# Two phases joined into one program: the first batch of phase two runs its selection, update and second LayerNorm among the stages of phase one's last batch

## What was changed

The two blocks become one. Phase one's engine programs take a function `beside(stage, n)`, which is called after the stages of the last batch and issues pieces of phase two's batch 0: constant sums, transposes, selection, gate, hidden update, update, second LayerNorm and its transposes. Phase two's opening then starts at the query/key projection. The normalize of batch 0 moves from VectorE to GpSimd, and so do the low parts of the phase-two weights. The last two residuals are added in place, and their statistics move into the body of batch 0 of phase two. The value projections of batch 0 move from ahead of the scores to between them. The loads of `wo1` and `down1` wait for the last output projection. Buffers of phase two are laid over buffers of phase one that die earlier.

The diff, cut to its core (comments with a # at the left name the engine):

```diff
-def layer0_attention(nc, a, kept):
+def no_piece(stage, n):
+    pass
+def layer0_attention(nc, a, kept, ctx):          # no block of its own any more; returns `first`
...
-        def _(pe):
+        def tensor(pe, beside):
...
-            def body(b, first):
+            def body(b, first, beside=no_piece):
...
                 for t in range(NT):
                     key_value(b, t)
+                    beside("key", t)
...
                     project(b, n)
+                    beside("project", n)
...
             body(0, True)
-            with pe.Fori(1, B) as b:
+            with pe.Fori(1, B - 1) as b:
                 body(b, False)
+            body(B - 1, False, beside)
...
 # GpSimd, first phase
-    keep(B - 1)
...
 # VectorE, first phase
             def residual(b):
                 dve.wait_ge(y_done, H0 * (b + 1))
...
+                if isinstance(b, int) and b > 1:
+                    dve.tensor_tensor(tiles(xs, b), bank_y4, tiles(xs, b), ALU.add).then_inc(res_ready, 1)
...
-            residual(B - 1)
-            residual_stats(B - 1, range(NT))
-            residual_merge(B - 1)
+            return residual, residual_stats, residual_merge
...
 # SyncE, first phase: update constants come behind the last split of xT
+            sp.wait_ge(xT_lo_ready, KD * B)
+            for dst, name in ((kept.down0, "down0"), (kept.bo, "bo")):
+                sp.dma_start(whole(dst), a[name]).then_inc(kept.update_in, 16)
...
 # SyncE, second phase
-            for dst, name in CONSTS:
-                sp.dma_start(whole(dst), a[name]).then_inc(consts_in, 16)
+            sp.wait_ge(ones_row_ready, 1)
+            sp.wait_ge(first.q_done, H0 * B)
+            key_ones(0)
+            sp.wait_ge(first.y_done, H0 * B)
+            sp.dma_start(wo[:, :, :], a["wo1"]).then_inc(wo_in, 16)
             sp.dma_start(down1[:, :, :], a["down1"]).then_inc(down1_in, 16)
-            sp.wait_ge(ones_row_ready, 1)
-            for half_ in range(2):
-                row = ROW_TILE * half_ + ROWS_S
-                sp.dma_start(ks[row:row + 2, :, :, :]...).then_inc(k_ones_in, 16)
+            key_ones(1)
             for i in range(4):
                 load_stack(0, i)
...
 # GpSimd, second phase
+            def beside(stage, n):
+                if stage == "setup":
+                    pool.memset(half[:, :], -0.5).then_inc(half_ready, 1)
+                if stage == "start":
+                    rstd_x1(0, 2)
+                    normalize_first()
+                if stage == "keys summed":
+                    hidden_update(0)
+                    split_weights(0, 0, RAW_SPLIT, wqkv_hi, wqkv_lo)
+                if stage == "scaled" and n == 9:
+                    rstd(2, 0)
+            first.gpsimd(pool, beside)
+            pool.wait_ge(first.y_done, H0 * B)
             pool.memset(v[:, :, :, :, :], 0.0).then_inc(zeros_ready, 1)
+            keep_x2(0)
...
+            split_weights(1, RAW_SPLIT, RAW_END, win_hi, win_lo)
             hidden_update(1)
...
 # TensorE, second phase
-            for i in range(2):
-                turn_x1(0, i)
...
-            for i in range(2):
-                select(0, i)
-            pe.wait_ge(consts_in, 16 * len(CONSTS))
-            turn_hm(0)
-            for i in range(2):
-                update(0, i)
-            for i in range(2):
-                turn_x2(0, i)
+            def beside(stage, n):
+                if stage == "key":
+                    if n == 0:
+                        constant_sums()
+                    if n in (1, 2):
+                        turn_x1(0, n - 1)
+                    if n == 3:
+                        select(0, 0)
+                if stage == "query":
+                    if n == 0:
+                        select(0, 1)
+                    if n == 6:
+                        take("n")
+                    if n == 7:
+                        last_read[0] = (first.m_lo_ready, maps + 1)
+                        turn_hm(0)
+                    if n == 8:
+                        take(0)
+                    if n == 10:
+                        last_read[0] = (first.m_lo_ready, maps + 3)
+                        pe.wait_ge(kept.update_in, 32)
+                        update(0, 0)
+                    if n == 13:
+                        last_read[1] = (first.m_lo_ready, maps + 4)
+                        update(0, 1)
+                if stage == "project":
+                    if n == 3:
+                        take(0)
+                    if n == 5:
+                        take(1)
+                    if n == 11:
+                        last_read[0] = (first.m_lo_ready, maps + 7)
+                        turn_x2(0, 0)
+                    if n == 13:
+                        last_read[1] = (first.m_lo_ready, maps + 8)
+                        turn_x2(0, 1)
+            first.tensor(pe, beside)
+            pe.wait_ge(w_lo_ready, 1)
             for i in range(2):
                 query_key(0, i)
-            for i in range(2):
-                value(0, i)
             for i in range(2):
                 turn_x1(1, i)
             for i in range(2):
                 select(1, i)
...
             for h in range(FIRST_LEAD):
                 for t in range(NT):
                     score(0, h, t)
-                if h < 2:
+                if h in (0, 1):
                     query_key(0, 2 + h)
-            turn_hm(1)
-            turn_max(0, 0)
-            pe.wait_ge(k_ones_in, 32)
+                if h in (2, 3):
+                    value(0, h - 2)
+                if h == 4:
+                    turn_max(0, 0)
+                if h == 5:
+                    turn_hm(1)
+            pe.wait_ge(k_ones_in, 64)
...
 # ScalarE, second phase
+            def beside(stage, n):
+                if stage == "key":
...
+                    if n in (1, 2):
+                        x1T_out(0, n - 1)
+                    if n == 2:
+                        squares(0, range(NT))
+                if stage == "state":
+                    act.wait_ge(first.sk_ready, NT * B)
+                    act.wait_ge(first.v_ready, NT * B)
+                    split_weights(0, 0, RAW_SPLIT, wqkv_hi)
+                if stage == "query":
+                    if n == 3:
+                        gate_exp(0)
+                    if n == 7:
+                        hmT_out(0)
+                if stage == "project":
+                    if n == 10:
+                        normalize(2, 0, xf, (0, 1))
+                    if n == 11:
+                        normalize(2, 0, xf, (2, 3))
+                    if n in (13, 15):
+                        x2T_out(0, (n - 13) // 2)
...
 # VectorE, second phase
+            def beside(stage, n):
+                if stage == "start":
+                    constant_products()
...
+                if stage == "keys":
+                    projections(0, 0)
+                if stage == "query":
+                    if n == 1:
+                        projections(0, 1)
+                    if n == 2:
+                        gate_scores(0)
+                    if n == 3:
+                        gate_pick(0)
+                    if n == 11:
+                        add_update(0, 0)
+                if stage == "project":
+                    if n == 5:
+                        add_update(0, 1)
+                    if n in (6, 7):
+                        update_stats(0, (0, 1) if n == 6 else (2, 3))
+                    if n == 8:
+                        merge(2, 0)
+                    if n == 14:
+                        x2T_rest(0, 0)
+            residual, residual_stats, residual_merge = first.vector(dve, beside)
+            x2T_rest(0, 1)
...
+            residual(B - 1)
...
+            # inside body(0), by step
+                    if b == 0 and n in (5, 11):
+                        residual_stats(2 + n // 11, range(NT))
+                    if b == 0 and n in (6, 12):
+                        residual_merge(2 + n // 12)
...
 # memory: buffers of the second phase are laid over first-phase buffers that die earlier
+        with ExitStack() as room:
+            self.sk, self.v0 = sb("sk", [NT, 512], home=room), sb("v0", [NT, 512], home=room)
+        self.x2T_hi, self.x2T_lo = sb("x2T_hi", [KD, T], F32R), sb("x2T_lo", [KD, T], F32R)
+        self.qk_hi, self.qk_lo = sb("qk_hi", [2, T], F32R), sb("qk_lo", [2, T], F32R)
...
-        layer0_attention(nc, a, kept)
-        update_attention_experts(nc, a, kept, out)
+        first = layer0_attention(nc, a, kept, ctx)
+        update_attention_experts(nc, a, kept, out, first)
```

More of the change, by code:

```diff
@@ L253, in sum_keys, with body @@
                     pool.tensor_tensor(sk_sum[:, :], sk[:, 0, :] if t == 1 else sk_sum[:, :], sk[:, t, :], ALU.add).then_inc(sk_sum_step, 1)
-            def body(b, last):
+            def body(b, to_keep, beside=no_piece):
+                beside("start", 0)
                 sum_keys(b)
-                if last:
+                if to_keep:
                     keep(b - 1)
```

(159 more changed lines are left out.)

177 lines of the change are left out of this document (85 added, 92 removed).

## What the kernel has to compute

```python
x = L0_attn_hidden_states                      # (4, 512, 256)
x = _layernorm(x + _L0_attn_ref(x, ...))       # linear attention, 16 heads of 128, elu+1, 4 key/value heads
x = _layernorm(x + _L0_ffn_ref(x, ...))        # per token: pick one of 8 rank-8 updates by a gate
x = _layernorm(x + _L1_attn_ref(x, ...))       # softmax attention, 16 heads of 16
x = _layernorm(x + _L1_ffn_ref(x, ...))        # 8 experts, top 2, with low-rank part
```

```python
x_diff = x[:, None] - select_mean_diff[None, :, None]
x_diff = x_diff / norm(x_diff, axis=3)
score = (einsum('nds,bntd->bnts', select_weight, x_diff) ** 2).sum(-1)
gate = sigmoid(imp_slope * (score - imp_center))
sel_scale, sel_idx = gate.max(axis=1)[..., None], gate.argmax(axis=1)
mod_x = einsum('btdh,btd->bth', lora_update[sel_idx], x - debias_w[sel_idx])
out = (1 - sel_scale) * x + sel_scale * (bias_w[sel_idx] + einsum('btdh,bth->btd', lora_degen[sel_idx], mod_x))
```

## Where the time went without the edit

| | |
|---|---|
| time, median of three (lowest, highest) | 812.0 us (811.83, 813.79) |
| profiled execution: its own time, and its span | 811.58 us, 809.8 us |
| busy: TensorE matmul, VectorE, ScalarE, GpSimd | 710.9, 510.7, 406.2, 105.8 us |
| HBM read, written | 12.60 MB, 2.10 MB |

### Profiler output for the unedited kernel

The page is one execution under the profiler, slowest core; times in us unless marked ns, Lnnn a source line. Parts: engine busy times, 40 slices in busy tenths (PEclk is TensorE's granted clock), DMA queues, the critical chain, the costliest instruction groups (busy, mean ns, idle before and its releaser), DMA issues.

```text
span 809.8 us, 11354 instructions
## 1 busy us (share of the span) xinstructions
PE 710.9 (88%) x4028; PEld 487.4 (60%) x4028; DVE 510.7 (63%) x1131; ACT 406.2 (50%) x746; POOL 105.8 (13%) x102
## 2 busy tenths in 40 slices
PE   4799999999999999746488998999999999999864
PEld 3677987898789878635233453455555555545453
DVE  3567556655765576553475677797978777772343
ACT  3475347534743574233003774576557656567222
POOL 0302320222022203241000100010002000000000
PEclk9999999999999999956555996999999989999758
DMA  8200000010000100003530480057002730000000
GB/s 341 101 0 2 27 1 1 2 42 0 0 0 0 72 0 0 19 30 45 70 42 2 57 102 2 2 71 89 1 2 31 93 62 3 1 2 28 26 1 26
DMA packets 13588, 28.23 MB, mean 35 GB/s; under 512 B 2592, under 2 KB 3432, under 8 KB 13032
## 3 DMA queue, kind: packets, MB, share of 16 engines
q1 hardware_dynamic: 13544, 27.68, 18.3%
HBM read 12.60 MB, written 2.10 MB: 18 GB/s over the span
## 4 chain that ended last, share of the span: by engine, by line
PE 38%; DVE 11%; ACT 3%; issue 2%; DMA 2%; POOL 1%; SPq 0%; ACTq 0%; POOLq 0%; DVEq 0%
PE bank_st L1061 8%; PE bank_c L1074 6%; DVE nmax L1561 5%; PE side L1011 4%; PE side L1132 3%; PE bank_s L1042 3%; PE side L1163 2%; PE side L994 1%; DMA ks<-qk_lo 1%; PE side L1092 1%; PE side L963 1%; PE side L1025 1%; ACT xk L1298 1%; DVE ln_bn L1519 1%; PE bank_t L1116 1%
## 5 line engine op out<-in xcount | busy, mean ns | idle before, releaser
L1561 DVE TENSOR_REDUCE nmax<-bank_s 128x1 f32<-128x512 f32 x256 | 164.5, 684 | 72.8 <-PE bank_s L1042 71.9
L1342 ACT ACTIVATE shared<-bank_st 128x512 f32<-128x512 f32 x256 | 139.1, 595 | 75.3 <-PE bank_st L1061 74.4
L1042 PE MATMUL bank_s<-ks,qs 48*128 48x512 f32 x256 | 117.3, 523 | 19.5 <-DVE nmax L1561 11.7
L1061 PE MATMUL bank_st<-qs,ks 50*128 50x512 f32 x256 | 104.1, 478 | 9.0 <-ACT shared L1342 5.4
L556 DVE SCALAR_TENSOR_TENSOR sq<-bank_q,bq,eq 128x512 f32<-128x512 f32 x64 | 47.6, 743 | 49.9 <-ACT eq L456 49.9
L1061 PEld LDWEIGHTS bank_st<-qs,ks 50*128 50x128 f32 x256 | 42.1, 195 | 57.9 <-issue 31.7
L379 PE MATMUL bank_y<-m_hi,s_lo 128*128 128x256 f32 x256 | 73.4, 287 | 3.2 <-POOL s_lo L239 3.2
L1074 PE MATMUL bank_c<-shared,v 128*32 128x512 f32 x512 | 74.3, 654 | 0.9 <-ACT shared L1342 0.9
L379 PE MATMUL bank_y<-m_lo,s_hi 128*128 128x256 f32 x256 | 72.1, 282 | 0.0
L379 PE MATMUL bank_y<-m_hi,s_hi 128*128 128x256 f32 x256 | 72.1, 282 | 0.0
L1042 PEld LDWEIGHTS bank_s<-ks,qs 48*128 48x128 f32 x256 | 47.1, 207 | 39.0 <-DVE nmax L1561 29.8
(11 more groups left out here) (242 smaller groups left out, 1338.3 us busy)
## 6 DMA issues: line engine op xcount, KB each, us to landing
qs<-qk_hi SPq DMA_DIRECT2D x16, 256.0 KB, 5.4
ks<-qk_hi SPq DMA_DIRECT2D x16, 256.0 KB, 9.9
xT<-in_xT SPq DMA_DIRECT2D x4, 512.0 KB, 5.2
sq<-in_wqT SPq DMA_DIRECT2D x2, 1024.0 KB, 9.2
wo<-in_woT SPq DMA_DIRECT2D x1, 2048.0 KB, 13.4
xs<-in_x SPq DMA_DIRECT2D x1, 2048.0 KB, 18.2
qs<-qk_lo SPq DMA_DIRECT2D x8, 256.0 KB, 7.7
ks<-qk_lo SPq DMA_DIRECT2D x8, 256.0 KB, 10.6
```

The lines of the kernel that those rows point to most:

```text
L1042: pe.matmul(bank_s[u % 2][:, :], qs[part, b % 2, slot, t * P:(t + 1) * P], ks[part, b % 2, slot, :], start=True, stop=True).then_inc(s_don ...
L1061: pe.matmul(bank_st[u % 2][:, :], ks[part, b % 2, slot, kt * P:(kt + 1) * P], qs[part, b % 2, slot, :], start=True, stop=True).then_inc(st ...
L1342: act.activation(probs[:, u % SLOTS, :], bank_st[u % 2][:, :], ACT.Exp, scale=SCALE1).then_inc(p_ready, 1)
L1561: dve.tensor_reduce(nmax[:, g, t, j:j + 1], bank_s[u % 2][:, :], AX.X, ALU.max, negate=True).then_inc(max_ready, 1)
```

## On the chip

The edit saved 2.8% of the run time.

| | before | after |
|---|---|---|
| time, median (lowest, highest), four runs each | 812.89 us (811.83, 818.28) | 790.68 us (788.22, 794.88) |
| ratio of after to before | | 0.9719, 95% interval 0.9653 to 0.9785 |
| profiled execution: its time, its span | 811.58, 809.8 us | 794.88, 793.1 us |

The change makes the kernel faster by 2.8%, about 22 us. The profiled execution of after is the slowest of its four.

A forecast was written before the change was run, and what follows sets the result against it. The prediction took TensorE to bound phase one's last batch, but to be mostly idle in the 35.4 us before phase two's query/key projection. Its terms, 24.6 - 5 - 1 = 18.6, rounded to 19 us, gave 793 us, range 784 to 803.

The forecast's parts named there:

- The query/key projection starts 24.6 us earlier: Start of phase two: 35.4 us between the phases, less 6.8, 3 and 1 us of costs, leaves 24.6 us gained.
- 6.8 us of TensorE work: Last batch of phase one: TensorE work from between the phases, at full clock, lands on a saturated engine, costing 6.8 us.
- 3 us of waits: Last batch of phase one: TensorE waits in order for VectorE and ScalarE pieces, estimated at 3 us.
- 1 us of a last copy: After the last projection of phase one: one x2T remainder is left, costing about 1 us.
- What the chain holds: Between the phases: residual, statistics, normalize, transposes, selection, gate, update and LN2 all go beside the last batch; 35.4 us.
- From the projection to the first score, no net change: Phase two's opening, 19.1 us set by stack transfers: faster clock may save 2 us, weight loads take about as much.
- Value projections moved between the scores, a charge of 5 us: Scores of phase two: value projections no longer hide in the wait for the stacks, partly fill gaps, and cost 5 us.
- The 7.4 us behind the charge: Value projections between the scores: three passes of 8 matmuls at about 308 ns take 7.4 us at the high clock.
- Statistics of the last two residuals in the first body, 1 us: Early in phase two: statistics of batches 2 and 3 on VectorE cost 1 us.
- the whole gain forecast: Whole kernel: 24.6 - 5 - 1 = 18.6, rounded to 19 us faster; chance of faster 0.93.
- The danger named: Last batch: TensorE waits at bank handovers, loses 20 us more, clock drops to 0.5, about 816 us; chance of slower 0.04.

## Review

### Why the prediction was right, and which of its terms were off

The main cause: before, TensorE ended the last output projection of phase one at 337.5 us and started the query/key projection of phase two at 372.9 us, and in these 35.4 us it mostly waited for a serial chain of small steps on four engines (it was busy 12.4 us, at clock 0.60). The change puts the chain beside a batch of 79.6 us in which TensorE was busy 78.0 us and the other engines had room (VectorE 48.4 us, ScalarE 41.5 us, GpSimd 15.5 us). With all the rest of the change kept and only the chain put back behind the batch, the kernel takes 807.8 us and its phase-two bodies start at 425.3 us; with the chain beside the batch, 787.3 us and 404.8 us on the same chip. That is 20.5 us both ways. The other 5 us at that point come from the rest of the change. With the chain put back the seam is still 7.0 us shorter than before. By the traces its first transposes start 4.6 us earlier, as they no longer stand behind the last batch's residual and statistics. The hidden update on GpSimd takes 1.05 us where it took 3.76 us, as VectorE no longer makes the low parts of the weights beside it. About 2 us of this go again in the two stretches behind; no run tried either of the two causes alone.

By this the trace agrees with the Trainium skill, "Trainium Architecture — The Big Picture", section "Inside one NeuronCore": each engine has an instruction stream of its own, and they meet only at semaphores. So pieces can be laid into the streams of a running batch, but each of them also blocks what stands behind it in its stream, as the 2.8 us wait below shows.

- **The query/key projection starts 24.6 us earlier: right in sum (25.0 us), not in its parts, and the close match is luck.** The forecast took 35.4 us of seam and paid 6.8 us of TensorE work, 3 us of waits and 1 us of a last copy, 10.8 us in all. The last batch grew by 10.8 us. With one VectorE copy moved one stage earlier it grew by 5.2 us at full clock: TensorE's busy time by 5.8 us (from 78.02 to 83.81), of which 0.6 us went into time in which it had been idle. The forecast of 6.8 us came from scaling the busy time of the seam by its granted clock, which read the busy time 1.0 us too high; why wasn't tried. The remaining 5.7 us are one wait of 2.8 us, close to the 3 us forecast, and 2.9 us for a stretch at clock 0.50 behind it, which the sum had no term for. In a second profile of the same kernel the two came to 4.6 us. TensorE waited for a 0.29 us VectorE copy, and 2.3 us of other VectorE work, a 1.22 us residual add among it, stood ahead of the copy. The last copy costs nothing at the end: the projection follows the last output matmul directly.
- **What the chain holds: misread.** The forecast counted the residual and the statistics of the last batch as steps that go beside that batch. They can't, as they need its output; the change takes them out of the chain instead, and they run later, in phase two.
- **From the projection to the first score, no net change: nearly right, in its reason too.** It was 19.1 us and is 20.1 us. The first projection matmuls take 2.76 us at the higher clock where they took 5.47 us, 2.7 us less. But the two loads of weights are now issued just ahead of the stack transfers on the same queue, and the last stack transfer is issued 4.0 us after the ScalarE copy ahead of it, where it was 1.3 us: at 7.4 us after the start of the projection in both kernels. It then takes 12.5 us where it took 11.7 us. With the chain put back, where these loads come at the start of the seam, the last stack transfer is again issued 1.3 us after that copy.
- **Value projections moved between the scores, a charge of 5 us: this is the term that was wrong, and mostly in sign too.** The forecast saw the added work and not the wait that it fills. The stretch from the first score to the bodies went from 38.4 to 36.8 us. In the kernel before, with that new order alone, it took 36.8 us as well: the scores became 4.1 us longer, and the 4.8 us of transposes, copy, issue and transfer that had stood between the last row maximum and the first body were covered; the body started 1.1 us earlier and the time was the same (ratio 1.0006). Only with the chain put back behind the batch, at clock 0.54, was the stretch longer, 39.7 us. The 7.4 us behind the charge were too high as well: they add up 24 durations of 308 ns, but these matmuls overlap, and one starts every 0.12 us at clock 1.00. In the changed kernel the 24 took 2.86 + 1.62 = 4.5 us.
- **Statistics of the last two residuals in the first body, 1 us: too much.** From the start of that body to the matmuls behind both statistics it was 38.7 us before and is 39.3 us after, in the profile with the same clock (0.79 in both), so they cost at most 0.6 us.
- **What happens in the bodies was left out.** At their start the change is 25.6 us ahead, 7 us more than the whole gain forecast. In one profiled execution the bodies then took 388.3 us, in another of the very same kernel 379.6 us, against 379.5 us before. The difference is TensorE busy 352.4 or 342.3 us on the same instructions at a mean clock of 0.89 or 0.92. The kernel before varies as well, between about 812 and 820 us on one chip. Differences of this size are enough to account for the medians, which lie 22 us apart in one set of runs (812.9 and 790.7) and 32.5 us in the other (819.8 and 787.3), while the start of the bodies says 25.6. That 793 us came so close to 790.7 is luck: the 5 us wrongly charged to the values stood in for the time that some executions lose to the clock.

The danger named, in-order waits at the bank handovers that cost 20 us more and drop the clock, was there in kind: one such wait, with its drop, and it cost 5.7 us.

### What to carry to other kernels

A serial chain of small steps at a seam between two phases is worth its length less the work that it adds, when it goes beside a batch that keeps one engine full: here 35.4 us came out and 10.8 us went in, and about half of the latter could be avoided. Place each piece so that what it waits for ended a stage earlier on every engine, and list the operations that stand ahead of the releasing one in its stream; one 0.29 us copy behind 2.3 us of other work cost 5.7 us. Don't add up the durations of matmuls that overlap; take the distance between their starts. Work put into a stage that ends in a wait should be charged only for what it exceeds the wait by.

### What the runs showed of the hardware

In the kernel before, GpSimd ran the four instructions of one hidden update in 3.76 us while VectorE ran two elementwise subtractions of 1.75 and 1.60 us beside them. The longest of the four took 1.74 us. The hidden updates of the other three batches took 1.05 to 1.06 us in the same kernel, and that of the first batch 1.05 us in the changed kernel with its pieces put behind the last batch, where GpSimd makes the low parts itself.

The granted TensorE clock differs between executions of one program, and the time goes with it. Eight runs of the changed kernel had mean clocks from 0.915 to 0.927 and times from 794.9 to 785.5 us, nearly in that order. In two profiles the same stretch took 18.92 us at clock 1.00 and 24.91 us at 0.73. In the stretch ahead of it TensorE had been busy 16.52 of 18.33 us at clock 1.00 in the first, and 18.67 of 19.87 us at 0.83 in the second. The Trainium skill, "TensorE: Matmul & The Clock Gate", section "Part 1: The HAM clock gate", says that the chip grants either 1.2 or 2.4 GHz by recent activity, and that its watch runs free of the kernel's start. The stretches at 0.50 and 1.00 agree with the two levels, and different placement in two executions fits a free-running watch. What tips it in one execution and not in the other wasn't tried and stays open. So differences of 3 to 9 us between kernels of this kind are to be read at points of the program in the trace, and not from a few times.
